# Group averages of a GroupNorm: 32x32 transposes on VectorE in place of two small products on TensorE

### Which function is being tuned?

```python
# x: (16, 512, 32, 32) float32; 32 groups of 16 channels; N = 32*32 = 1024
h = _group_norm(x, gn_w, gn_b)            # mean and variance over the 16 channels of a group and N
qkv = jnp.einsum('bchw,oc->bohw', h, qkv_w) + qkv_b[None, :, None, None]
q, k, v = jnp.split(qkv, 3, axis=1)       # each reshaped to (B, N, C)
scale = 1.0 / np.sqrt(Cs)
attn = jax.nn.softmax(jnp.einsum('bnc,bmc->bnm', q, k) * scale, axis=-1)
h = jnp.einsum('bnm,bmc->bnc', attn, v)
h = jnp.einsum('bchw,oc->bohw', h, proj_w) + proj_b[None, :, None, None]   # h back in (B, C, H, W)
return x + h
```

### Which lines change?

The sums over the 16 channels of a group are made on VectorE: a column per channel tile is transposed in blocks of 32x32, summed over groups of 16 along the free axis, scaled and spread back over the 16, and transposed back. This is done twice (mean, then variance) in one function, `group_stats`, of 14 operations, which stands in O after the last low part of ch 0. `norm_coefs` on GpSimd moves from ahead of the first sum over partitions to between the two sums. The four normalizations on ScalarE move behind `p_hi_half(1, 2)`, and `inverted(0)` on VectorE moves ahead. The two products with `gavg`, their waits and `gavg` itself are gone.

```diff
@@ -97,11 +97,11 @@
     VPN = len(V_PARTS)
     V_AT = {p: i + 1 for i, p in enumerate(V_PARTS)}
     Q = NT // 2
-    STATS = 2 * CT + 8
+    STATS = 2 * CT + 14
+    SQ = 32
     SUBS = 4
     NEWTON = 3
     COEFS = 4 * NEWTON + 3
@@ -142,7 +142,10 @@
         ob = sb("ob", [P, CT, CH])
         res = sb("res", [P, CT, CH])
         acc, tot = sb("acc", [P, 2, CH]), sb("tot", [P, 2, CH])
-        gavg = sb("gavg", [P, P])
+        ones = sb("ones", [P, P])
+        chan, chan_t, group_t, group = (sb(n, [P, SQ]) for n in ("chan", "chan_t", "group_t", "group"))
+        group_v, gsum = sb("group_v", [P, SQ]), sb("gsum", [P, SQ // GS])
+        gmean, vhalf = group[:, 0:CT], group_v[:, 0:CT]
         gnw, gnb = sb("gnw", [P, CT]), sb("gnb", [P, CT])
         bqkv = sb("bqkv", [P, 3 * CT])
         bq, bv = bqkv[:, 0:CT], bqkv[:, 2 * CT:3 * CT]
@@ -150,9 +153,8 @@
         gbias, tbias, obias = sb("gbias", [P, CT]), sb("tbias", [P, 2]), sb("obias", [P, CT])
         bn = sb("bn", [P, CT, 2, 6])
         bn4 = bn[:, :, :, :].rearrange("p j a (s v) -> p j (a s) v", v=3)
-        msum, vsum = sb("msum", [P, CT]), sb("vsum", [P, CT])
         dmean, dsq, dvar = (sb(n, [P, CT, SUBS]) for n in ("dmean", "dsq", "dvar"))
-        gmean, vhalf, rstd, newt, c15 = (sb(n, [P, CT]) for n in ("gmean", "vhalf", "rstd", "newt", "c15"))
+        rstd, newt, c15 = (sb(n, [P, CT]) for n in ("rstd", "newt", "c15"))
         ha, hm, hb = (sb(n, [P, CT]) for n in ("ha", "hm", "hb"))
 
         few = sb("few", [P, 2, CH // P])
@@ -258,39 +260,42 @@
             src = xs_tile(j)[:, half * CH:(half + 1) * CH] if first or j >= 2 else ob[:, part, :]
             nc.vector.bn_stats(bn[:, j, half, :], src).then_inc(stat, 1)
 
-        def channel_means(dve, b):
-            dve.wait_ge(stat, at(b, STATS, 2 * CT))
-            nc.vector.reduce_sum(msum[:, :], bn4[:, :, :, 1], AX_X).then_inc(stat, 1)
-
-        def group_mean_mm(pe, b, bank):
-            pe.wait_ge(stat, at(b, STATS, 2 * CT + 1))
-            nc.tensor.matmul(ps[:, bank, 0:CT], gavg[:, :], msum[:, :], start=True, stop=True).then_inc(grp_mm, 1)
-
-        def group_deviation(dve, b, bank):
-            k = 2 * CT + 1
-            dve.wait_ge(grp_mm, at(b, 2, 1))
-            nc.vector.tensor_copy(gmean[:, :], ps[:, bank, 0:CT]).then_inc(stat, 1)
+        def over_groups(dve, b, k, out, scale, offset):
+
+            dve.wait_ge(stat, at(b, STATS, k))
+            nc.vector.transpose(chan_t[:, :], chan[:, :]).then_inc(stat, 1)
             dve.wait_ge(stat, at(b, STATS, k + 1))
+            nc.vector.reduce_sum(gsum[:, :], chan_t[:, :].rearrange("p (g s) -> p g s", s=GS), AX_X).then_inc(stat, 1)
+            dve.wait_ge(stat, at(b, STATS, k + 2))
+            nc.vector.tensor_scalar(group_t[:, :].rearrange("p (g s) -> p g s", s=GS),
+                                    gsum[:, :].unsqueeze(2).broadcast_to([P, SQ // GS, GS]),
+                                    scale, offset, ALU.mult, ALU.add).then_inc(stat, 1)
+            dve.wait_ge(stat, at(b, STATS, k + 3))
+            nc.vector.transpose(out[:, :], group_t[:, :]).then_inc(stat, 1)
+
+        def group_stats(dve, b):
+
+            k = 2 * CT
+            if isinstance(b, int) and b == 0:
+                dve.wait_ge(consts, 2)
+            dve.wait_ge(stat, at(b, STATS, k))
+            nc.vector.reduce_sum(chan[:, 0:CT], bn4[:, :, :, 1], AX_X).then_inc(stat, 1)
+            over_groups(dve, b, k + 1, group, 1.0 / (GS * SUBS), 0.0)
+            k += 5
+            dve.wait_ge(stat, at(b, STATS, k))
             nc.vector.tensor_tensor(dmean[:, :, :], bn4[:, :, :, 1],
-                                    gmean[:, :].unsqueeze(2).broadcast_to([P, CT, SUBS]),
+                                    gmean.unsqueeze(2).broadcast_to([P, CT, SUBS]),
                                     ALU.subtract).then_inc(stat, 1)
+            dve.wait_ge(stat, at(b, STATS, k + 1))
+            nc.vector.tensor_tensor(dsq[:, :, :], dmean[:, :, :], dmean[:, :, :], ALU.mult).then_inc(stat, 1)
             dve.wait_ge(stat, at(b, STATS, k + 2))
-            nc.vector.tensor_tensor(dsq[:, :, :], dmean[:, :, :], dmean[:, :, :], ALU.mult).then_inc(stat, 1)
-            dve.wait_ge(stat, at(b, STATS, k + 3))
             nc.vector.scalar_tensor_tensor(out=dvar[:, :, :], in0=bn4[:, :, :, 2], scalar=SUBS / N,
                                            in1=dsq[:, :, :], op0=ALU.mult, op1=ALU.add).then_inc(stat, 1)
-            dve.wait_ge(stat, at(b, STATS, k + 4))
-            nc.vector.reduce_sum(vsum[:, :], dvar[:, :, :], AX_X).then_inc(stat, 1)
-
-        def group_var_mm(pe, b, bank):
-            pe.wait_ge(stat, at(b, STATS, 2 * CT + 6))
-            nc.tensor.matmul(ps[:, bank, 0:CT], gavg[:, :], vsum[:, :], start=True, stop=True).then_inc(grp_mm, 1)
-
-        def rsqrt_seed(dve, b, bank):
-            dve.wait_ge(grp_mm, at(b, 2, 2))
-            nc.vector.tensor_scalar(vhalf[:, :], ps[:, bank, 0:CT], EPS, 0.5, ALU.add, ALU.mult).then_inc(stat, 1)
+            dve.wait_ge(stat, at(b, STATS, k + 3))
+            nc.vector.reduce_sum(chan[:, 0:CT], dvar[:, :, :], AX_X).then_inc(stat, 1)
+            over_groups(dve, b, k + 4, group_v, 0.5 / (GS * SUBS), 0.5 * EPS)
             dve.wait_ge(stat, at(b, STATS, STATS - 1))
-            nc.vector.tensor_scalar(rstd[:, :].bitcast(I32), vhalf[:, :].bitcast(I32), -0.5,
+            nc.vector.tensor_scalar(rstd[:, :].bitcast(I32), vhalf.bitcast(I32), -0.5,
                                     float(0x5F3759DF - 0x400000), ALU.mult, ALU.add).then_inc(stat, 1)
 
         def norm_coefs(pool, b):
@@ -379,7 +384,7 @@
         WQ, WK, WV, WPT = range(4)
         PAIRS = ((WQ, WK), (WV, WPT))
         RAW, WS_HI, WS_LO = (raw0, raw1), (ws0_hi, ws1_hi), (ws0_lo, ws1_lo)
-        U_BANK, O_BANK, NORM_BANK = 6, 4, 7
+        U_BANK, O_BANK = 6, 4
         POOL_TILES = 2
 
         def quarter(row):
@@ -420,8 +425,6 @@
                 for j in range(CT):
                     if pair == 1 and t == 0 and j == U_BANK - CT:
                         pe.wait_ge(vec_out, 1)
-                    if pair == 1 and t == 0 and j == NORM_BANK - CT:
-                        pe.wait_ge(stat, STATS - 1)
                     js = slice(j * P, (j + 1) * P)
                     mm = product(pair * CT + j, (hi[:, 0, t, js], lo[:, 0, t, js]),
                                  (hi[:, 1, t, :], lo[:, 1, t, :]), t == 0, t == CT - 1)
@@ -462,30 +465,21 @@
             for vec, src in ((gnw, gn_w), (gnb, gn_b), (bqkv, qkv_b), (bp, proj_b)):
                 pool.dma_start(vec[:, :], src).then_inc(small_in, 16)
             nc.gpsimd.memset(c15[:, :], 1.5).then_inc(consts, 1)
-            nc.gpsimd.memset(gavg[:, :], 1.0 / (GS * SUBS)).then_inc(consts, 1)
-            pool.wait_ge(consts, 2)
-            g3 = gavg[:, :].rearrange("p (g s) -> p g s", s=GS)
-            nc.gpsimd.affine_select(out=g3, in_=g3, compare_op=ALU.is_ge, fill=0.0, base=0,
-                                    pattern=[[-GS, P // GS], [0, GS]], channel_multiplier=1).then_inc(consts, 1)
-            pool.wait_ge(consts, 3)
-            nc.gpsimd.affine_select(out=g3, in_=g3, compare_op=ALU.is_ge, fill=0.0, base=GS - 1,
-                                    pattern=[[GS, P // GS], [0, GS]], channel_multiplier=-1).then_inc(consts, 1)
+            nc.gpsimd.memset(chan[:, :], 0.0).then_inc(consts, 1)
+            nc.gpsimd.memset(ones[:, :], 1.0).then_inc(consts, 1)
             pool.wait_ge(small_in, 4 * 16)
             for t in range(POOL_TILES):
                 weight_lo(pool, ws_lod_pool, 1, t)
             norm_coefs(pool, 0)
 
-            pool.wait_ge(consts, 4)
-            nc.gpsimd.partition_all_reduce(tot[:, 0, 0:P], gavg[:, :], P, RMAX).then_inc(changed, 1)
+            pool.wait_ge(consts, 3)
+            nc.gpsimd.partition_all_reduce(tot[:, 0, 0:P], ones[:, :], P, RMAX).then_inc(changed, 1)
 
         def pe_setup(pe):
             weight_product(pe, 0)
             pe.wait_ge(small_in, 4 * 16)
             vector_product(pe, raw0, bq, U_BANK, (0, 1))
-            pe.wait_ge(consts, 4)
-            group_mean_mm(pe, 0, NORM_BANK)
             vector_product(pe, raw0, bq, U_BANK, (2, 3))
-            group_var_mm(pe, 0, NORM_BANK)
             weight_product(pe, 1)
             pe.wait_ge(wm_lod, 7)
 
@@ -522,9 +516,7 @@
                 weight_lo(dve, ws_lod, 0, t)
             for part in range(2 * CT):
                 channel_stats(dve, 0, part)
-            channel_means(dve, 0)
-            group_deviation(dve, 0, NORM_BANK)
-            rsqrt_seed(dve, 0, NORM_BANK)
+            group_stats(dve, 0)
             dve.wait_ge(vec_mm, 1)
             nc.vector.tensor_copy(gbias[:, :], ps[:, U_BANK, 0:CT]).then_inc(vec_out, 1)
             dve.wait_ge(vec_out, 1)
@@ -629,8 +621,6 @@
                         pe.wait_ge(s_out7, at(b, 4, 2 + i + 1))
                     else:
                         pe.wait_ge(v_out7, at(b, 4, i + 1))
```

(33 more changed lines are left out.)

### Where does the old version spend its time?

How to read it: one execution, slowest core, us unless ns; L and a number is a source line. 1 busy time by engine, 2 the same in 40 slices (tenths; PEclk the granted TensorE clock), 3 DMA queues, 4 the chain that set the end, 5 groups by cost and what they waited for, 6 DMA issues and landing times.

```text
span 1988.3 us, 29129 instructions
## 1 busy us (share of the span) xinstructions
PE 1977.9 (99%) x10016; PEld 1694.6 (85%) x10016; DVE 1621.5 (82%) x2261; ACT 1003.9 (50%) x1522; POOL 309.3 (16%) x328
## 2 busy tenths in 40 slices
PE   8999999999999999999999999999999999999999
PEld 7888888888888888888888888888888888888887
DVE  7797887978879688796987979788797887969868
ACT  6464454644545455454644546445464454545542
POOL 2030210302102020020201203021020210202001
PEclk8999999999999999999999999999999999999999
DMA  5423425244152431525233342341524315252232
GB/s 201 181 106 118 145 77 198 81 142 158 32 200 84 176 121 53 180 85 200 95 105 131 102 179 100 126 148 58 200 79 155 146 32 200 85 192 104 73 119 75
DMA packets 74203, 250.60 MB, mean 126 GB/s; under 512 B 13184, under 2 KB 14208, under 8 KB 65984
## 3 DMA queue, kind: packets, MB, share of 16 engines
q1 hardware_dynamic: 73488, 248.40, 35.3%
q0 software_dynamic: 688, 1.85, 0.3%
HBM read 209.20 MB, written 40.96 MB: 126 GB/s over the span
## 4 chain that ended last, share of the span: by engine, by line
PE 97%; DMA 1%; DVE 1%; SPq 0%; ACT 0%; POOL 0%; issue 0%; ACTq 0%
PE ps L374 32%; PE ps L375 32%; PE ps L376 32%; DMA pv_lo<-pv_keep 1%; DMA xs_b<-in_x 0%; PE ps L435 0%; DVE bn L259 0%; DMA pv_keep<-tot 0%; SPq L409 0%; ACT xs_a L321 0%; PE ps L287 0%; PE ps L267 0%; ACT xs_b L321 0%; DVE res L340 0%; DVE xs_a L342 0%
## 5 line engine op out<-in xcount | busy, mean ns | idle before, releaser
L374 PE MATMUL ps<-pt_hi,v_hi 128*128 128x512 f32 x1024 | 398.5, 389 | 0.0
L375 PE MATMUL ps<-pt_lo,v_hi 128*128 128x512 f32 x1024 | 398.5, 389 | 0.0
L376 PE MATMUL ps<-pt_hi,v_lo 128*128 128x512 f32 x1024 | 398.3, 389 | 0.0
L374 PE MATMUL ps<-g_hi,h_hi 128*128 128x512 f32 x896 | 348.5, 389 | 0.0
L375 PE MATMUL ps<-g_lo,h_hi 128*128 128x512 f32 x896 | 348.5, 389 | 0.0
L376 PE MATMUL ps<-g_hi,h_lo 128*128 128x512 f32 x896 | 348.5, 389 | 0.0
L374 PE MATMUL ps<-pv_hi,h_hi 128*128 128x256 f32 x896 | 256.1, 286 | 0.1
L375 PE MATMUL ps<-pv_lo,h_hi 128*128 128x256 f32 x896 | 253.6, 283 | 0.0
L376 PE MATMUL ps<-pv_hi,h_lo 128*128 128x256 f32 x896 | 253.5, 283 | 0.0
L1248 POOL PARTITION_ALL_REDUCE tot<-acc x32 | 70.3, 2198 | 1146.1 <-DVE acc L1044 1146.1
L376 PEld LDWEIGHTS ps<-pt_hi,v_lo 128*128 128x128 f32 x1024 | 192.3, 188 | 40.0
(11 more groups left out here) (141 smaller groups left out, 3405.7 us busy)
## 6 DMA issues: line engine op xcount, KB each, us to landing
res<-in_x SPq DMA_DIRECT2D x31, 1024.0 KB, 5.2
pv_hi<-pv_keep SPq DMA_DIRECT2D x16, 1792.0 KB, 7.3
pv_lo<-pv_keep SPq DMA_DIRECT2D x16, 1792.0 KB, 11.2
wm_hi<-wm_keep SPq DMA_DIRECT2D x15, 1792.0 KB, 7.3
wm_lo<-wm_keep SPq DMA_DIRECT2D x15, 1792.0 KB, 11.2
xs_b<-in_x SPq DMA_DIRECT2D x17, 1024.0 KB, 5.0
xs_a<-in_x SPq DMA_DIRECT2D x16, 1024.0 KB, 4.8
ob<-in_x SPq DMA_DIRECT2D x15, 1024.0 KB, 6.9
```

Source lines behind the costliest of these rows:

```text
L374: nc.tensor.matmul(ps[:, bank, cs], lh, rh, start=first, stop=False, skip_group_check=seeded)
L375: nc.tensor.matmul(ps[:, bank, cs], lh, rl, start=False, stop=False, skip_group_check=seeded)
L376: return nc.tensor.matmul(ps[:, bank, cs], ll, rh, start=False, stop=last, skip_group_check=seeded)
```

### How long did it take before?

| | |
|---|---|
| time, median of 3 runs | 1987.64 us |
| the profiled execution | 1990.04 us, its span 1988.3 us |
| busy: TensorE, VectorE, ScalarE, GpSimd | 99%, 82%, 50%, 16% |
| granted TensorE clock, mean of the span | 0.997 |
| chain that ended last | TensorE 97%, DMA 1%, VectorE 1% |
| one batch, from VectorE's first addition in G to the next one's | 121.27 us (1018.77 to 1140.04) |
| that batch: `norm_coefs` on GpSimd | 1088.98 to 1096.68 |
| first sum over partitions, GpSimd | 1106.73 to 1110.20 |
| second sum over partitions, GpSimd | 1116.10 to 1120.18 |
| four normalizations, ScalarE L321 | 1106.21 to 1110.83 |
| `h_sums` on VectorE begins | 1117.01 |
| reciprocal of the second sum, VectorE L978 | 1126.11 |
| last part of h (L332), then `divided(1, ...)` (L989) | 1134.66, 1136.05 |

### Faster or slower?

New time over old: 1.0494, so slower.

The changed kernel takes 2085.83 us, the median of 4 runs (2085.46 to 2086.3), beside 1987.74 us for the kernel before (4 runs, 1987.3 to 1987.95): the ratio is 1.0494, 95% interval 1.0476 to 1.0512. It is 98 us slower, 6.5 us for each of the 15 batches whose code prepares a next one.

What follows compares the result with a forecast made beforehand. TensorE, busy 99% of the span, was taken to bound the kernel. Removed products alone would give 1980 us; 15 x 7 = 105 us of waiting, less 8, gave 2085 us, range 1990 to 2140.

Steps and rivals of the forecast that it cites:

- a wait of 7 us a batch: TensorE's likeliest wait in each of 15 batches, within 5 to 9 us: 15 x 7 = 105 us, less 8.
- Without the two products TensorE gains 0.23 us for each, 7 us in all: TensorE's stream loses two products over groups in each of 15 batches: 30 save 7 us, under 1 us more in setup.
- The switch of GpSimd costs about 10 us each way: GpSimd between the two sums: 10.04 us idle going to the reduction, 10.76 us going to small operations; both hidden before.
- The small operations are slowed by VectorE beside them and end near 1122: GpSimd's coefficients: 1.26 us instead of 0.20 beside VectorE's operation; start near 1115, end near 1122, against 1096.7 before.
- The normalizations end near 1127 and VectorE stands until then before `h_sums`: Four normalizations end near 1127, against 1110.8 before; VectorE waits until then instead of entering `h_sums` at 1117.
- The second sum's reciprocal comes near 1139 and holds up the rest of h: Second sum on GpSimd starts near 1132, against 1116.1; its reciprocal near 1139 delays h, making VectorE 10 to 13 us late.
- Before, VectorE finishes h 0.17 us after the outputs could be divided: In the kernel before, VectorE was read as finishing h just 0.17 us after the outputs could be divided.
- TensorE waits for the bank of the second half of G, 5 to 9 us a batch, after a slack of about 5 us: TensorE has about 5 us slack until it needs that bank, then waits 5 to 9 us a batch, likeliest 7.

### Why was the prediction right?

The forecast was 2085 us, slower by 98 us, and the kernel took 2085.83 us. The direction and the main mechanism, later coefficients that make TensorE wait, were right. The places of the waits and the size of the switches were not, and the closeness of the number is luck: a wait of 7 us a batch was forecast and 4.5 us were measured, while about 2 us a batch of slowed matmuls, which made up for it, had no term.

**The main cause** is the place of GpSimd's 15 small operations of the GroupNorm coefficients. Put between two reductions over the partitions, they start 7.24 us after the first one ends and the second one 5.88 us after them, and beside VectorE's large operations they take 10.2 us. The coefficients come 25 us later in the batch, h of the next batch 9.1 us later, and TensorE waits. With only this order, that of the normalizations and that of one reciprocal put into the old kernel, products kept, the time was 2072.74 us against 1988.29: 84 of the 98 us. With the transposes alone, in the old order, it was 1983.0 us. From 2072.74 us to the changed kernel are 13 us more, although the two products are gone, which was worth 5.3 us; so the 14 small operations at their new place on VectorE cost about 18 us, an estimate from these differences.

Step by step:

- *Without the two products TensorE gains 0.23 us for each, 7 us in all.* About right: with the transposes alone the gain was 5.3 us, 1.7 us less, and its trace has 2.4 us of short waits behind the setup where the kernel before has 0.7 us.
- *The switch of GpSimd costs about 10 us each way.* This step failed, in size. The 10.04 us of idle ahead of the reduction held a wait for its input; the switch itself was 5.88 us, and the way back 7.24 us. The 10.76 us that were taken for the way back stood in the setup ahead of the first selection on `gavg`, with no reduction before it. With the 49.9 us between the two batches that are compared taken off, the small operations started at 1111.3, not at 1115, and the second sum at 1127.4, not at 1132.
- *The small operations are slowed by VectorE beside them and end near 1122.* The mechanism holds (1.25 us instead of 0.20 for single ones), and they ended at 1121.5. They took 10.2 us, not the 7 that were forecast, which made up for the earlier start. The Trainium skill, "GPSIMD Engine Reference", section "Key points", names a cause: GpSimd shares its SBUF interfaces with VectorE, with contention where a VectorE instruction has two SBUF inputs. The trace agrees in that the long ones stand beside such subtractions and additions: the one of 1.25 us starts at 1162.30, a subtraction of 1.23 us on VectorE at 1162.27.
- *The normalizations end near 1127 and VectorE stands until then before `h_sums`.* Right: they ended at 1126.2, after 6.06 us of idle on VectorE.
- *The second sum's reciprocal comes near 1139 and holds up the rest of h.* Wrong: it ran at 1135.4 and waited for nothing. The outputs were divided 9.1 us late, not 10 to 13.
- *Before, VectorE finishes h 0.17 us after the outputs could be divided.* The 0.17 us are VectorE's idle time between the last part of h and the division that waits for it. What was inferred is nearly so: TensorE's last matmul of these outputs starts at 1135.44, and the last part of h ends at 1135.89.
- *TensorE waits for the bank of the second half of G, 5 to 9 us a batch, after a slack of about 5 us.* The waits were 4.5 us a batch in the mean, under the range; the loss of 6.5 us a batch is reached only with the slowed matmuls. The slack of 5 us was read from no row; in the batch that was read 9.1 us of lateness gave 5.85 us of gaps, which leaves about 3.3 us. The places were wrong too. TensorE waited first for the last low part of the softmax operand (2.85 us), which VectorE makes behind the first parts of h, then for a bank of the next G's first half that ScalarE fills behind the last high part of h (3.00 us). The bank that was named is in none of its waits.
- *What was missing is the clock.* After the gaps the granted clock fell to 0.50 for 3.4 us, which lost 1.6 us in the batch that was read. The forecast had no such term. Over all 15 batches the slowed matmuls cost about 30 us, against 67.6 us of waits, and the mean granted clock fell from 0.997 to 0.984.

Two switches and slowed small operations were not taken apart by a run: with the small operations on VectorE both went away together, and the kernel took 2035.98 us. That is still 48 us above the kernel before, most of it a wait of 1.8 us a batch for VectorE, which then carried about 6 us of small operations there.

The waits are one lateness. With the first one removed, by making the last softmax parts ahead of h, the second grew from 2.85 to 5.55 us, and the kernel became slower, 2105.37 us: behind the one long gap slowed matmuls lost 2.6 us. Behind the two short ones they lost 1.6 to 1.8 us, and that in 6 of 15 batches; in the other 9 they stood ahead of the second wait and shortened it.

### What carries over to other kernels?

On GpSimd the order of kinds of work is a cost of its own: group elementwise operations on one side of all reductions, so that each switch falls into idle time, and do not count idle time ahead of a reduction as the switch before the arrival of its input has been taken off. Before moving a stage later in the code, follow what reads its result to the bounding engine through every in-order queue, since here it reached TensorE through two queues in which unrelated work stood behind it. When a wait is removed, look where the same lateness comes up next and what the granted clock does behind a longer gap; here the 98 us could be had back, with 5 more, by making the same arithmetic at the old places.

### What did the hardware show unexpectedly?

- GpSimd's switch before a reduction starts when the wait in front of the reduction is met, not when the operation before it ends: 6.1 and 6.3 us from the last input to the reduction in two kernels whose idle times were 10.04 and 7.55 us, with the `MODIFY_POOL_CONFIG` records 0.4 us behind the input in both.
- One gap of TensorE of 5.7 us was followed by 5.3 us at the half clock; two gaps of about 3 us, 11 us apart, by 3.4 us of it. In another batch of the changed kernel the granted clock was 0.53 and 0.61 in the 4 us behind the first gap (1438 to 1442) and 1.00 behind the second, and the second wait was then 1.52 us instead of 2.85: matmuls slowed ahead of a wait shortened the wait and cost nothing here, behind it they cost time.
- A 128x32 transpose in blocks of 32x32 took 0.21 us on VectorE, and the chain of 14 dependent small operations 3.1 us.
